# Counting edges and finding maxima: a block's decode moved by one part, and half of one head's ranking moved to ScalarE

**Profiler page.** How to read it: one execution, slowest core, us unless ns; L and a number is a source line. 1 busy time by engine, 2 the same in 40 slices (tenths; PEclk the granted TensorE clock), 3 DMA queues, 4 the chain that set the end, 5 groups by cost and what they waited for, 6 DMA issues and landing times. The chain is left out here.

```text
span 4063.2 us, 62612 instructions
## 1 busy us (share of the span) xinstructions
PE 2935.0 (72%) x16277; PEld 2367.0 (58%) x16278; DVE 1966.3 (48%) x4374; ACT 1235.8 (30%) x2583; POOL 1139.5 (28%) x918
## 2 busy tenths in 40 slices
PE   3123366674777775896599969996886895797895
PEld 2011234443566655795255669996785784597784
DVE  5688875554565546444734441112347223544322
ACT  1065634554233311231122313332341222242221
POOL 0006222123876660232000013332000563000463
PEclk9567788887788786898899879998896997897998
DMA  2401254455444433663364456664782774486576
GB/s 74 163 16 33 65 93 137 162 177 180 111 107 96 98 80 123 220 181 104 112 221 159 155 205 182 181 181 106 268 285 101 190 189 129 168 300 216 147 191 192
DMA packets 365136, 619.61 MB, mean 152 GB/s; under 512 B 74644, under 2 KB 294424, under 8 KB 347384
## 3 DMA queue, kind: packets, MB, share of 16 engines
q1 hardware_dynamic: 268184, 521.04, 38.4%
q0 software_dynamic: 80000, 88.55, 11.6%
q10 hardware_dynamic: 16800, 8.20, 0.9%
HBM read 452.80 MB, written 167.64 MB: 153 GB/s over the span
## 5 line engine op out<-in xcount | busy, mean ns | idle before, releaser
L2517 ACT ACTIVATE blk_hidT<-blk_h,blk_w 128x128 f32<-128x128 f32 x1152 | 329.3, 368 | 861.2 <-PE blk_h L2475 861.2
L2439 POOL DMA_INDIRECT blk_xg<-xn,gidx x200 | 197.0, 985 | 1364.4 <-POOLq L74 954.4
L2475 PE MATMUL blk_h<-blk_xT,blk_w 128*128 128x128 f32 x4608 | 553.9, 277 | 0.0
L838 PE MATMUL cnt_acc<-cnt_hot_cell,cnt_hot_src 125*128 x1216 | 285.4, 391 | 355.5 <-DVE cnt_hot_cell L991 351.8
L2475 PEld LDWEIGHTS blk_h<-blk_xT,blk_w 128*128 128x128 f32 x4608 | 536.7, 194 | 0.6
L2485 PE MATMUL blk_y<-ffn_w,blk_hidT 128*128 x2304 | 530.2, 379 | 0.0
L2450 POOL DMA_INDIRECT xres<-blk_y,sidx x200 | 315.6, 1578 | 578.9 <-DVE blk_y L2553 405.0
L2485 PEld LDWEIGHTS blk_y<-ffn_w,blk_hidT 128*128 128x128 f32 x2304 | 422.6, 190 | 49.9 <-issue 0.7
L2550 DVE TENSOR_TENSOR blk_y<-blk_y,ffn_b 128x256 f32<-128x256 f32 x200 | 85.0, 425 | 718.8 <-PE blk_y L2485 710.9
L1602 POOL DMA_INDIRECT att_got<-feat,att_index x272 | 387.6, 1425 | 155.4 <-issue 84.3
L838 PEld LDWEIGHTS cnt_acc<-cnt_hot_cell,cnt_hot_src 125*128 x1216 | 134.0, 110 | 498.3 <-issue 449.5
(11 more groups left out here) (421 smaller groups left out, 4366.7 us busy)
## 6 DMA issues: line engine op xcount, KB each, us to landing
blk_w<-in_L_w1b SPq DMA_DIRECT2D x88, 1028.0 KB, 5.4
blk_w<-in_L_w1b SPq DMA_DIRECT2D x112, 514.0 KB, 4.6
agg_block<-adj SPq DMA_DIRECT2D x50, 832.0 KB, 4.4
adj<-cnt_strip SPq DMA_DIRECT2D x25, 1600.0 KB, 7.1
adjT<-cnt_counts SPq DMA_DIRECT2D x25, 1600.0 KB, 10.4
agg_block<-adj SPq DMA_DIRECT2D x50, 768.0 KB, 4.2
agg_block<-adjT SPq DMA_DIRECT2D x25, 832.0 KB, 4.4
agg_feat<-feat SPq DMA_DIRECT2D x150, 128.0 KB, 4.4
```

The source lines that it names most:

```text
L838: ins = e.matmul(acc[i % 2][h][:, 0:HALF], hot_src[:, at, n, :].rearrange("p a d -> p (a d)"), hot_cell[:, at, n, h * HALF:(h + 1) * HALF] ...
L2439: e.indirect_dma_start(xg[:, b % B4, :], None, K.xn, bass.IndirectOffsetOnAxis(ap=K.gidx[:, b:b + 1], axis=0)).then_inc(gathered[b % B4], 16)
L2475: ins = e.matmul(h_ps[s][c // 4][:, (c % 4) * 128:(c % 4 + 1) * 128], w1[:, s4, h * F + c * 128:h * F + (c + 1) * 128], xT[:, s, h, :], st ...
L2517: e.activation(hidT[:, s, c, :], h_ps[s][c // 4][:, (c % 4) * 128:(c % 4 + 1) * 128], func, bias=w1[:, s4, H * F + c:H * F + c + 1]).then_ ...
```

**Timings so far.**

- time, median of 3 runs: 4068.07 us (4064.73 to 4074.93)
- the profiled execution's own time; its span: 4065.12 us; 4063.2 us
- whole span, busy: TensorE / VectorE / ScalarE / GpSimd: 72% / 48% / 30% / 28%
- 180 to 500 us (ranking, mostly the first group), busy: TensorE / VectorE / ScalarE: 119 / 280 / 184 us of 320
- 540 to 860 us (counting with product and decode), busy: TensorE / VectorE / ScalarE: 214 / 186 / 146 us of 320

**Task.**

```python
for hd in range(H):                       # H = 4
    z = h @ W[hd].T
    s_src = z @ a_src                     # one score per node
    s_dst = z @ a_dst
    e = leaky_relu(s_src[src] + s_dst[dst], 0.01)
    m = segment_max(e, dst, num_segments=3125)
    ex = exp(e - m[dst])
    ...                                   # softmax over a node's edges, weighted sum of z[src]
```

**Change tried.** A decode in the middle groups is issued ahead of the fourth part (`i == 3`) rather than ahead of the third. Of the third head, the even blocks (13 of 25) are ranked on ScalarE, the odd ones still on VectorE: 63 rankings on ScalarE and 37 on VectorE, where there were 50 and 50. `places` converts the third head's two kinds of sums in two strided operations.

```diff
-        BY_SIGN = (0, 1)
-        BY_LESS = (2, 3)
+        def by_sign(t, h):
+            return h < 2 or (h == 2 and t % 2 == 0)
+
+        def signs_ahead(t, h=0):
+
+            return 2 * t + (t + 1) // 2 + h
...
-        def ranks_at(k, i, heads):
+        def ranks_at(k, i, sign):
...
-            every = [(t, h) for t in range(*BATCHES[k]) for h in heads]
+            every = [(t, h) for t in range(*BATCHES[k]) for h in range(HEADS) if by_sign(t, h) == sign]
...
-                                for t, h in ranks_at(k, i, BY_SIGN):
-                                    if t > 0 or h != BY_SIGN[0]:
-                                        e.wait_ge(compared, len(BY_SIGN) * t + BY_SIGN.index(h))
+                                for t, h in ranks_at(k, i, True):
+                                    if t > 0 or h > 0:
+                                        e.wait_ge(compared, signs_ahead(t, h))
...
-                    e.wait_ge(compared, len(BY_SIGN) * end)
+                    e.wait_ge(compared, signs_ahead(end))
...
-                    link(e.tensor_scalar(place[:, first:end, 2:4], less[:, 2:4, first:end].rearrange("p h t -> p t h"), 2.0, 1.0, ALU.mult, ALU.add))
+                    link(e.tensor_scalar(place[:, first:end, 3:4], less[:, 3:4, first:end].rearrange("p h t -> p t h"), 2.0, 1.0, ALU.mult, ALU.add))
+                    even, odd = first + first % 2, first + 1 - first % 2
+                    link(e.tensor_scalar(place[:, even:end:2, 2:3], less[:, 2:3, even:end:2].rearrange("p h t -> p t h"), -1.0, float(NP), ALU.mult, ALU.add))
+                    link(e.tensor_scalar(place[:, odd:end:2, 2:3], less[:, 2:3, odd:end:2].rearrange("p h t -> p t h"), 2.0, 1.0, ALU.mult, ALU.add))
...
-                                for t, h in ranks_at(k, i, BY_LESS):
+                                for t, h in ranks_at(k, i, False):
...
-                            elif i == 2 and late(j, U):
+                            elif i == 3 and late(j, U):
                                 decode(g - 1, k)
```

**Forecast.** VectorE was taken to set the pace in the first five blocks, and a VectorE-TensorE drain once a block to cost the middle groups. 4068 - 25 - 50 = 3993 us; predicted 3995 us, range 3965 to 4035.

**Effect.** The kernel now needs 1.2% less time.

The changed kernel takes 4021.52 us (median; 4015.87 to 4025.95) against 4069.72 us before (4064.73 to 4074.93): a ratio of 0.9881, 95% interval 0.9862 to 0.9899, or 48 us less.

What follows compares the result with a forecast made beforehand.

Steps and rivals of the forecast that it cites:

- the decode's term: Middle groups: decoding one part later lets VectorE build one-hots during the product, saving 3.3 of 4.15 us for 15 decodes, 50 us.
- The first group's term: First five blocks: 13 rankings moved, VectorE loses 46 us, ScalarE gains 41 us; not all comes back, 25 us taken.
- its total wait of 221.1 us: First five blocks: ScalarE's whole wait for TensorE's counts, said to be well above the 41 us of added ranking.
- The forecast way to slower: Half of ScalarE's added 41 us lands on the path and the decode's wait moves to the fourth part: about 4088 us; slower 0.04.

**Why the prediction was right in its direction, and where its sum was off.**

**The main cause of the outcome is the drain around the decode.** VectorE waited, in order, for a product that TensorE began only when it had counted the second part (in the block that was read, 2.8 us after the wait had started), and with VectorE standing still there were no one-hots, the tiles of edges that TensorE counts from, for TensorE to go on with. Moving the decode alone by one part took the kernel from 4067.57 to 4025.54 us; moving the product one part earlier instead, with the decode left alone, took it to 4023.69 us. In blocks 6 to 19, each with a decode that the diff moves, VectorE's wait for the product fell from 58.0 to 18.1 us, and the blocks became shorter by 39.8 us. The mechanism was forecast as it is, and so was the direction: 4021.52 us lies in the range of 3965 to 4035 us, toward its upper end.

**The size of the decode's term was 50 us and is about 40.** The forecast took 3.3 of the 4.15 us of wait in each of 15 blocks. The 14 blocks from 6 to 19 gave 39.8 / 14 = 2.8 us each, and block 5, the first with a decode, hardly any (48.2 to 47.4 us). There the gain was lost at once: the scan that fills the table stands at the start of block 6, and VectorE, earlier now, waited 9.18 us instead of 4.14 for the transfer that brings in the table's data. The forecast named what eats the rest, the decode now standing ahead of the fourth part's one-hots; in the traced block TensorE still waits 1.39 us there, and VectorE still waits 18.1 / 14 = 1.3 us per block for the product.

**The first group's term, for the rankings in the first five blocks, was 25 us and is 17.** The gain is that of the five rankings that VectorE loses up to the end of block 0, and not of thirteen. At 3.545 us they would be 17.7 us, and 17.5 us were measured; that the two agree so well is in part luck. Up to ScalarE's fourth copy of counts in block 0 four of the five show (14.5 us). The fifth was lost, because ScalarE, with seven rankings behind each of three copies, was already the pace there, and the last 3.1 us come from ScalarE, which has one ranking fewer behind that copy. About 1 us of the 17.5 was there before any ranking: VectorE started its first one 0.85 us earlier, and with the decode moved alone the first copy came 1.2 us earlier too.

The sum took 25 us, more than these five are worth, so it counted on some 7 us from the eight rankings in blocks 1 to 3. That is the part that failed: these blocks took 187.8 us before and 188.1 after. The forecast had seen the reason, ScalarE "with four rankings behind each of three copies" (so it is in blocks 1 and 3; block 2 has three behind each of four), but it judged ScalarE's room by its total wait of 221.1 us, and that total was the wrong number. A single one of its waits, the one ahead of the first copy, is 115.6 us long and ends before ScalarE has ranked anything. In block 3, 13.1 us stand ahead of the block's first copy: there ScalarE has finished its rankings and waits until VectorE has turned their sums into ranks and built the next one-hots. Between the parts of block 3 there were 5.2 us of room for three more rankings of 3.16 us, and the block became 3.7 us longer; in block 1 there were 12.4 us, and it became 3.4 us shorter. All 13 rankings moved alone took the kernel only from 4067.57 to 4056.58 us. With the whole change but the eight rankings of blocks 1 to 3 left on VectorE, those blocks took 188.2 us against 188.1 with all thirteen moved, and the kernel 4015.56 us.

The Trainium skill gives a price for the instruction that ranks on ScalarE, in the page "ScalarE: Activation LUTs", section "What ACT_TABLE_LOAD costs": an ACTIVATE with a per-partition bias takes about 280 ns plus 0.833 ns per column. An estimate by that for 3200 columns is 2946 ns; the trace has 2965 ns, and 192 ns more for the instruction that reads the sum. The Trainium skill, in the page "TensorE: Matmul & The Clock Gate", section "Architectural detail: the array is 16× 32×32, not 1× 128×128", calls ScalarE's queue strictly first in, first out. The trace agrees: in block 3 a ranking ends at 461.4 us and the copy that TensorE's accumulator waits for starts at 461.41, its counts being ready.

**What was not in the sum is some 9 us given back behind the change.** Block 24, the last, was opened 54.6 us earlier, but the span became only 45.4 us shorter. Moving the decode alone gave back 3.4 us of its gain behind that point, and moving the rankings alone none. Blocks 20 to 23 took 78.0 us before and with the decode moved alone, and 80.8 to 83.4 us in the changed kernel and the three others (rankings moved alone, only five of them moved, product moved). In the two short cases VectorE waited there 7.9 and 7.7 us for products at a granted clock of 0.90; in the others it waited 10.5 to 13.1 us, at 0.86 to 0.89. The code there is the same. Why it ran in one way or the other, and whether the change has a part in it, was not isolated and stays open; executions of the unchanged kernel alone range from 4063.01 to 4077.17 us.

**The forecast way to slower** (ScalarE's longer queue costs more than VectorE saves, and the decode's wait only moves on) **did not come**, but half of it is in the trace: ScalarE's longer queue did hold back the copies, and VectorE did wait 29.7 us more at the places, where it turns the sums into ranks. It only cancelled the gain of the eight rankings.

**What to carry to other kernels.**

Between an instruction that starts a result on another engine and the one that reads it, leave a portion of other work on the reading engine. Here two engines that feed each other drained together, and the wait was paid twice in a block: 4.15 us on VectorE, then 4.46 us on TensorE. It made little difference which of the two ends was moved (42 us for the reader, 44 us for the product). Before giving work to an engine that looks idle, count its room between the instructions that others wait for, stretch by stretch: a total of idle time can consist of waits that the added work cannot fill.

**What the runs showed of the hardware.**

Behind the longer idle time TensorE also ran at the lower clock. In the block that was read before the change, its 8 counting matmuls behind the idle time of 4.46 us take 2.83 us, with a granted clock of 0.50 from 663.9 to 666.8 us, the lower level of 1.2 GHz; in the changed kernel's block the same 8 matmuls behind 0.17 us of idle take 1.51 us, at a granted clock of 1.00, that is 2.4 GHz. Over blocks 6 to 19 the granted clock rose from 0.87 to 0.90. How much of the 39.8 us the clock gave was not isolated, but it looks small: with only five rankings moved, and the same code in these blocks, the granted clock was 0.95, and they took 251.4 us against 254.5.

What I had not expected is how far unchanged stages wander: from the opening of block 24 to the end, the six traces show 3112.1 to 3122.0 us for the same code. A difference of a few microseconds between two such kernels has to be read in the stage that was changed, not in the whole span.
